# Window attention of a four-block tower: V products beside Q and K, residual copies two and three steps earlier, layer norm placed elsewhere on two engines

### What is the reference?

```python
def _L1_attn_ref(x, w_qkv, w_proj, b_proj, rel_bias):
    DIM, WS, H, HD = 64, 64, 8, 8
    ...
    xw = x.reshape(B, nw, WS, C)
    qkv = jnp.einsum('bnwc,oc->bnwo', xw, w_qkv)
    qkv = qkv.reshape(B, nw, WS, 3, H, HD)
    ...
    attn = jnp.einsum('bnhqd,bnhkd->bnhqk', q, k) * SCALE
    attn = attn + rel_bias[rel_idx]
    attn = jax.nn.softmax(attn, axis=-1)
    out = jnp.einsum('bnhqk,bnhkd->bnhqd', attn, v)
    out = jnp.transpose(out, (0, 1, 3, 2, 4)).reshape(B, nw, WS, C)
    out = jnp.einsum('bnwc,oc->bnwo', out, w_proj) + b_proj
    ...
h = _L0_tok_ref(x, ...)
h = _layernorm(h + _L0_attn_ref(h, ...), axis=-1)   # state-space scan
h = _layernorm(h + _L0_ffn_ref(h, ...), axis=-1)    # 16 experts
h = _layernorm(h + _L1_attn_ref(h, ...), axis=-1)   # window attention
h = _layernorm(h + _L1_ffn_ref(h, ...), axis=-1)    # routed layers
```

### What does the change do?

The eight window products of V for a half follow directly on its K and Q products on TensorE, before the experts' last three units for the first half and before the scores of attention unit 1 for the second half. ScalarE copies the first half's V ahead of the experts' second-half layer norm. The two copies of the attention's input into the residual banks (VectorE) move from steps 4 and 6 of the attention to steps 2 and 3. For the first half of the attention's layer norm, the matmuls on TensorE move ahead of the V products of unit 6 and the projection of unit 4, and the squares on ScalarE move behind the copy of unit 7's transposed probabilities.

```diff
@@ TensorE
                     mm(ps[:, K_BANK[c], :], ak_bd[:, :], h[2][:, TOK[c]], start=True, stop=True).then_inc(sem["ak_ps"], 1)
                     mm(ps[:, Q_BANK[c], :], aq_bd[:, :], h[2][:, TOK[c]], start=True, stop=True).then_inc(sem["aq_ps"], 1)
-
-                def att_v(c):
                     for w in range(NW // NC * c, NW // NC * (c + 1)):
                         for a in range(2):
                             m = mm(ps[D * a:D * a + D, 4 + c, (w % 8) * D:(w % 8 + 1) * D],
...
                 expert_out(FFN_UNITS - 1)
                 norm(1, range(NN // NC, NN))
-                att_v(0)
...
                 for s in range(1, NM + 5):
                     if s < NM:
                         att_scores(s)
-                    if s == 1:
-                        att_v(1)
                     if 0 <= s - 2 < NM:
                         att_turn(s - 2)
+                    if s == NM + 1:
+                        pe.wait_ge(sem["biased"], at(pair, "biased", NM))
+                        norm(2, range(NN // NC))
                     if 0 <= s - 3 < NM:
                         att_values(s - 3)
                     if s == NM + 4:
                         f_in(0)
                     if 0 <= s - 5 < NM:
                         att_proj(s - 5)
-                    if s == NM + 1:
-                        pe.wait_ge(sem["biased"], at(pair, "biased", NM))
-                        norm(2, range(NN // NC))
@@ ScalarE
                 att_inputs(0)
+                v_blocks(0)
                 norm(1, range(NN // NC, NN))
-                v_blocks(0)
                 att_inputs(1)
                 v_blocks(1)
                 for s in range(NM + 4):
@@ ScalarE
-                    if s == NM:
-                        squares(2, range(NN // NC))
                     if 0 <= s - 1 < NM:
                         m_ = s - 1
                         act.wait_ge(sem["probT_ps"], at(pair, "probT_ps", m_ + 1))
@@ ScalarE
+                    if s == NM:
+                        squares(2, range(NN // NC))
                     if s == NM + 1:
                         roots(2, range(NN // NC))
                     if 0 <= s - 2 < NM:
@@ VectorE
                     if s < NM:
                         bias_max(s)
-                    if s in (4, 6):
-                        dve.tensor_copy(ps[:, 4 + s // 2, :], h[2][:, TOK[s // 2 - 2]]).then_inc(sem["h2_kept"], 1)
+                    if s in (2, 3):
+                        dve.tensor_copy(ps[:, 4 + s, :], h[2][:, TOK[s - 2]]).then_inc(sem["h2_kept"], 1)
                     if s >= 4:
                         att_norm(s - 4)
```

### What did one profiled run look like?

How to read it: one execution, slowest core, us unless ns; L and a number is a source line. 1 busy time by engine, 2 the same in 40 slices (tenths; PEclk the granted TensorE clock), 3 DMA queues, 4 the chain that set the end, 5 groups by cost and what they waited for, 6 DMA issues and landing times.

```text
span 1368.2 us, 17283 instructions
## 1 busy us (share of the span) xinstructions
PE 1164.9 (85%) x6090; PEld 500.9 (37%) x6090; DVE 892.7 (65%) x844; ACT 623.6 (46%) x887; POOL 621.5 (45%) x373
## 2 busy tenths in 40 slices
PE   7867799988976779998896777999889677899987
PEld 3322243346422234334632223433463232333355
DVE  4599964465659896446565989544646598954464
ACT  1453443357254434336716443434570733343367
POOL 1469825422007991542200899254210199824330
PEclk9979999999997999999998899999999799999999
DMA  9334424220013431332002344233100134423310
GB/s 297 116 113 153 147 66 139 97 59 2 16 50 114 162 143 62 128 100 50 2 16 65 115 148 167 65 114 99 39 2 16 66 138 153 139 75 99 97 29 17
DMA packets 63846, 125.73 MB, mean 92 GB/s; under 512 B 10738, under 2 KB 29074, under 8 KB 63250
## 3 DMA queue, kind: packets, MB, share of 16 engines
q1 hardware_dynamic: 62498, 119.97, 26.7%
q10 hardware_dynamic: 1264, 4.66, 1.2%
HBM read 119.33 MB, written 5.26 MB: 91 GB/s over the span
## 4 chain that ended last, share of the span: by engine, by line
PE 54%; DVE 15%; POOL 13%; issue 7%; ACT 7%; DMA 3%; SPq 1%; POOLq 0%; DVEq 0%; ACTq 0%
PE ps L749 8%; PE ps L740 7%; POOL scratch L500 7%; PE ps L727 7%; DVE scratch L1324 6%; PE ps L677 5%; PE ps L589 4%; PE ps L601 4%; DVE scratch L1313 3%; PE ps L655 2%; PE ps L621 2%; POOL scratch L522 2%; PE ps L883 2%; PE ps L565 2%; DMA scratch<-c_rows 2%
## 5 line engine op out<-in xcount | busy, mean ns | idle before, releaser
L500 POOL TENSOR_TENSOR scratch<-scratch 128x1024 f32<-128x1024 f32 x124 | 291.4, 2368 | 300.7 <-DVE scratch L1324 300.7
L677 PE MATMUL ps<-scratch,consts 128*128 128x512 f32 x512 | 258.1, 638 | 16.3 <-POOL scratch L500 16.1
L1360 DVE TENSOR_TENSOR scratch<-scratch,ps 128x1024 f32<-128x1024 f32 x108 | 131.9, 1221 | 158.4 <-PE ps L740 87.4
L1060 ACT ACTIVATE ps<-steps,vec 128x1024 f32<-128x1024 f32 x128 | 143.1, 1118 | 194.5 <-DVE scratch L1324 192.5
L1324 DVE TENSOR_TENSOR_SCAN scratch<-ps,scratch 128x1024 f32<-128x1024 f32 x100 | 225.5, 2278 | 0.5
L655 PE MATMUL ps<-bc,pick 128*128 128x512 bf16 x256 | 84.9, 416 | 122.1 <-DVE scratch L1313 79.1
L1111 ACT ACTIVATE scratch<-ps 128x1024 f32<-128x1024 f32 x108 | 110.6, 1024 | 170.1 <-PE ps L727 170.0
L515 POOL TENSOR_TENSOR xc<-h_odd,zs 128x512 f32<-128x512 f32 x64 | 80.5, 1276 | 182.1 <-DMA zs<-gate_rows 110.5
L677 PEld LDWEIGHTS ps<-scratch,consts 128*128 128x128 f32 x512 | 101.0, 203 | 136.4 <-issue 91.2
L727 PE MATMUL ps<-h_odd,w 64*128 64x512 f32 x512 | 143.7, 645 | 3.0 <-ACT scratch L1111 3.0
L1313 DVE TENSOR_TENSOR scratch<-steps,ps 128x1024 f32<-128x1024 f32 x100 | 122.1, 1221 | 36.4 <-PE ps L655 30.8
(11 more groups left out here) (190 smaller groups left out, 1593.0 us busy)
## 6 DMA issues: line engine op xcount, KB each, us to landing
scratch<-c_rows SPq DMA_DIRECT2D x128, 512.0 KB, 3.7
zs<-gate_rows SPq DMA_DIRECT2D x128, 128.0 KB, 3.0
xc<-gate_rows SPq DMA_DIRECT2D x112, 128.0 KB, 3.1
steps<-routed_table SPq DMA_DIRECT2D x128, 64.5 KB, 1.9
decayT<-in_decayT SPq DMA_DIRECT2D x8, 512.0 KB, 8.0
work<-in_table ACTq DMA_DIRECT2D x1, 2064.0 KB, 12.0
routed_table<-work SPq DMA_DIRECT2D x1, 2064.0 KB, 6.4
w<-in_w ACTq DMA_DIRECT2D x4, 512.0 KB, 14.9
```

What stands on the lines that cost most here:

```text
L500: pool.tensor_tensor(hc_slot(k), hs_slot(k), c_slot(k), ALU.mult).then_inc(sem["hc_ready"], 1)
L677: m = mm(ps[:, 6 + c, :], ident, hc_slot(k)[:, c * CH:(c + 1) * CH], start=(n == 0), stop=(n == NS - 1))
L1060: act.activation(banks(dA_bank(k)), dt[:, k // NS, :], ACT.Exp, scale=v("A", k % NS))\
L1360: dve.tensor_tensor(hidden_slot(j), silu_slot(j), ps[:, h2_bank(j):h2_bank(j) + 2, :], ALU.mult).then_inc(sem["hidden"], 1)
```

### What were the times without the change?

| | before |
|---|---|
| median of 3 runs | 1369.96 us |
| lowest, highest | 1369.94, 1370.03 us |
| the profiled execution's time | 1369.96 us |
| its span in the profile | 1368.2 us |
| PE busy | 1164.9 us (85%) |
| DVE busy | 892.7 us (65%) |
| ACT busy | 623.6 us (46%) |
| POOL busy | 621.5 us (45%) |
| chain that ended last | PE 54%, DVE 15%, POOL 13%, issue 7%, ACT 7%, DMA 3% |

### Did it help?

Run time went up by 1.6%.

The changed kernel takes 1391.53 us (median; 1387.76 to 1394.49) against 1369.95 us before: ratio 1.0158, interval 1.0132 to 1.0186, that is 21.6 us slower. The range forecast ended at 1389 us. Its four runs lie 6.7 us apart, the four of the kernel before 1.6 us. This is not firm: beside the experiments, on other chips, four runs of the changed kernel lie 3.1 us apart, and 19 and 15 runs of the kernel before 3.2 and 3.6 us.

A forecast was written before the change was run, and what follows sets the result against it. Latency along the engines' program order, with no engine full, was taken as the bound around the attention. 1.8 + 2.1 = 3.9 us per pair, less up to 0.3, gave 14.4 to 15.6 us over four pairs: 1385.0 us, range 1377 to 1389.

The forecast's parts named there:

- That the change costs time, by order and not by work: Whole kernel: work count stays the same, each moved step priced by what it holds up; slower, chance 0.90.
- The price of that chain, 2.1 us per pair: Attention's end: squares after the copy, then second mean, V of unit 6, logarithm and exponential; roots start 2.1 us later.
- The 0.3 us that it gave the second mean: Attention's end, TensorE: after waiting for the squares it needs 0.3 us for the second mean, before V of unit 6.
- The delay at the attention's start, 1.8 us per pair: Attention's start: early V of both halves makes unit 1's scores 1.1 + 1.15 - 0.4 = about 1.8 us later, passed on.
- The early copy of V and of the residual: Attention: ScalarE's early V copy and the two residual copies fall into idle time, giving back at most 0.3 us.

### Why was the prediction wrong in size and right in direction?

**That the change costs time, by order and not by work: right.** The prediction forecast 15 us, the sum of a delay at the attention's start and one at its end in each of four pairs; the kernel became 21.6 us slower (1391.5 against 1370.0 us, ratio 1.0158, interval 1.0132 to 1.0186; beside the experiments, on another chip, 1389.9 against 1370.8 us). All engines but TensorE were busy as long as before.

**The main cause of the outcome is the layer norm's part at the attention's end:** with it alone in the kernel before, the time was 1385.0 against 1370.5 us, 14.5 us. The squares now follow ScalarE's copy of the last transposed probabilities, TensorE's mean matmuls wait for them, and the V products of unit 6, queued behind those, hold up the logarithm on ScalarE that stands ahead of the roots (the layer norm's own logarithm and exponential), on which the next stage hangs. With only TensorE's half of the move the kernel took 1371.6 us, with only ScalarE's half 1370.9 us (before: 1370.5 and 1370.8 us). At its place, TensorE's half cost 0.8 us per pair and ScalarE's 0.3 us, and both together 2.35 us where the clock held and 4.2 us where it fell. One half alone leaves the other engine something to do meanwhile; both together chain them.

**The price of that chain, 2.1 us per pair: the step that failed.** The prediction said that the roots start 2.1 us later. As a latency at the full clock this was nearly right: in the changed kernel with 1.3 us of extra matmuls as a filler in TensorE's new wait, the attention's end was 2.3 us longer than before in every pair. (The 0.3 us that it gave the second mean, from the end of the squares to V of unit 6, measured 0.75 us there.) But it took every duration at the full clock; a fall of the clock stood nowhere in the sum. TensorE waits 1.5 us for a copy, as before, transposes for 1.1 us, and now also waits 1.57 us for the squares. In that second wait or at most 0.5 us behind it the granted clock fell to half, 1.2 GHz, in three of four pairs of one execution of the changed kernel and in two of another. There the four mean matmuls took 1.6 to 2.0 instead of 1.1 us, eight V products 0.65 instead of 0.42 us, and the attention's end was longer by 3.7 to 4.15 us. In the first of these executions its excess sums to 13.7 us instead of the 8.4 us forecast; with the filler it sums to 9.1 us, no pair had a fall there, and the time was 3.4 us lower (1386.6 against 1389.9 us). The intervals of these two times overlap, but each of the four runs with the filler lies below each of the four without. The Trainium skill, page "TensorE: Matmul & The Clock Gate", section "Part 1: The HAM clock gate (the "warmup" mystery)", says that the array's clock has two states, half rate when it has been idle and full rate when busy, and that the window in which activity is judged is free-running and does not start anew with the kernel. This case agrees with the two states: granted clocks of 0.50 and 1.00 behind the same wait of 1.57 us in different pairs of one execution. That the same wait has a fall behind it in some pairs and none in others fits a free-running window, but no run here tests it.

**The delay at the attention's start, 1.8 us per pair: right at its place, wrong as a term of the sum.** V ahead of the last expert units and ahead of the scores of unit 1 made this stage 1.7 to 2.3 us longer per pair, 7.8 us in all, where 7.2 us was forecast. In the pair with 2.3 us the transposes of unit 1 ran largely at half clock (1.79 us instead of 1.09). The steps were right too: in that pair the second half's K came 0.7 us later and the scores of unit 1 1.8 us later. But with these moves alone, 7.5 us at this place, the kernel took 1372.7 against 1370.5 us, 2.2 us more. And a mere delay of 1.7 us per pair at the same place, two extra matmuls, 6.8 us at this place, cost 4.1 us. In those profiles other stages, with unchanged code, were shorter. One place where such time can come and go is the middle of the scan: a fall of the clock there goes with about 1.5 us per pair, and it stood in all four pairs of the kernel before, in one pair with these moves alone, in two with the mere delay, but in one pair of one execution of the changed kernel and in all four of another. How much of this is a return of the delay and how much is difference from run to run stays open: the stages outside the attention summed to 2.4 us less than before in one profile of the changed kernel and to 2.0 us more in the other.

**The early copy of V and of the residual: idle time, at most 0.3 us gained.** ScalarE's V copy did run in idle time. A gain from the residual copies is not seen beside the rest and was not measured by itself.

The forecast's two errors have opposite signs: the clock added 3 to 5 us that it did not have (13.7 and 12.4 us at the attention's end in two executions, 9.1 us with the filler), and the start passed on less than it had. Only the first could have pushed the time beyond the upper end of its range. With the filler, and so without falls at the attention's end, the changed kernel was 15.8 us slower than the kernel before; that this is near the forecast 15 us is in part luck, as the start by itself passed on only 2.2 of the 7.2 us forecast for it. The separate parts (14.5 and 2.2 us) add to 16.7 us. That is 2.4 us short of the changed kernel on its second chip, which the intervals allow, and 4.9 us short of its first measure; that rest is not explained.

### What carries over to other kernels?

When a step moves later on one engine and its consumer moves earlier on another, price both together: either half cost at most 1 us in the time here (0.8 and 0.3 us per pair at its place) and both 14.5 us, because the work that used to fill each engine's wait was queued behind the wait. Where a new wait of TensorE arises close to another, price what follows at both clock levels, 1.10 and 2.04 us for the same four matmuls, and widen the range to the slow side. A delay found in one stage is not yet a delay of the kernel: with only the early V and the early copies, 7.5 us at the attention's start became 2.2 us in the time. And one profile does not tell where the clock falls: two executions of the changed kernel met the fall in the scan in one and in four of the four pairs.

### What did the runs show of the hardware that was not expected?

Ahead of each fall at the attention's end stood two waits of TensorE, 1.5 and 1.57 us, with 1.07 us of matmuls between them; over three executions the granted clock fell to half in the second wait or just behind it in seven of twelve pairs, and with 1.3 or 2.6 us of filler matmuls in the second wait's place in none of eight. Which pairs meet a fall differs between executions of one kernel. An fp32 matmul with 512 columns took 0.86 us at the full clock, recorded as two instructions, which made a filler of three such matmuls 2.6 us long where 1.3 us was meant.
